# Moving a guard's verdict from behind the last chunk to among the last chunks

### What does this kernel compute?

```python
x = x + conv(gn(x))                      # depthwise 3x3, 5x5, 7x7 on three thirds of 96 channels
x = x + wkv(gn(x))                       # x: 32 x 96 x 56 x 56, gn: group norm, 32 groups

def wkv(x):                              # tokens t = 0..3135, channels c
    k, v, r = x @ Wk.T, x @ Wv.T, x @ Wr.T
    def step((p, q, o), (kt, vt)):       # numerically stable recurrence
        no = max(o, u + kt);  A = exp(o - no);  Bw = exp(u + kt - no)
        y = (A * p + Bw * vt) / (A * q + Bw)
        no2 = max(w + o, kt); A2 = exp(w + o - no2); B2 = exp(kt - no2)
        return (A2 * p + B2 * vt, A2 * q + B2, no2), y
    h = sigmoid(r) * 0.5 * (scan forward + scan backward)
    h = (h - mean(h)) * rsqrt(var(h) + 1e-5) * ln_g + ln_b
    return h @ Wo.T
```

### Which lines change?

The judging is split into three steps that stand in the lists of order. `judge.3` and `flag.3` stand around VectorE's `finish.3.4`, `breaches.3` behind TensorE's `variance.3.5`. Each engine's wait for the flag and its register load become a step `asked.3`, for VectorE, TensorE and SyncE some steps ahead of the end, for ScalarE and GpSimd behind their last step. Only the branch itself stays at the end. One memset (`tick`) goes from `judge` into the guarded program, where a handshake of TensorE and VectorE now precedes the rest; that program isn't run here.

```diff
--- before.py
+++ after.py
@@ -227,7 +227,7 @@
     to.0.0 windows.1.2 windows.1.1 to.0.2 to.0.4 to.0.6 to.0.8 to.0.10 windows.1.0 pixels.2 to.1.0-3 windows.2.2
     to.1.4-6 windows.2.1 to.1.7-8 windows.2.0 to.1.9-11 pixels.3 store.0.0 to.2.0 windows.3.2 store.0.1
     windows.3.1 to.2.1-5 store.0.2-3 to.2.6-9 store.0.4 to.2.10 windows.3.0 store.0.5 to.2.11 store.0.6 to.3.0
-    store.1.0-2 to.3.1-2 store.1.3 to.3.3 store.1.4 to.3.4-10 store.1.5 to.3.11 store.1.6 store.2.0-6 store.3.0-6
+    store.1.0-2 to.3.1-2 store.1.3 to.3.3 store.1.4 to.3.4-10 store.1.5 to.3.11 store.1.6 store.2.0-6 store.3.0-4 asked.3 store.3.5-6
 """
 ACT_ORDER = """
     spread.0.0-3 scale1.0 scales.0 windows.0.0-3 high.0.0 spread.0.4 windows.0.4 high.0.1 windows.0.5 spread.0.5
@@ -256,7 +256,7 @@
     invert.3.4 deviation.2.6 invert.3.5 gates.3 gate.3.0-1 finish.2.5 gate.3.2-6 logs.3 invert.3.6-8 finish.2.6
     invert.3.9 square.3.0 invert.3.10 square.3.1 deviation.3.0 square.3.2 deviation.3.1 invert.3.11 deviation.3.2
     square.3.3 finish.3.0 invert.3.12 deviation.3.3 finish.3.1 square.3.4 invert.3.13 finish.3.2 deviation.3.4
-    square.3.5 finish.3.3 square.3.6 deviation.3.5-6
+    square.3.5 finish.3.3 square.3.6 deviation.3.5-6 asked.3
 """
 POOL_ORDER = """
     shift.0 mask.0.0 low.0.0 mask.0.1 low.0.1 mask.0.2 low.0.2 mask.0.3 shift.1 low.0.3 mask.0.4-5 low.0.4
@@ -268,7 +268,7 @@
     low.3.0 quotient.1.5-8 gate.1.7-8 low.3.1-2 quotient.1.9-10 gate.1.9 quotient.1.11-12 gate.1.10 quotient.1.13
     mask.3.4 quotient.2.0-2 gate.1.11 low.3.3-4 quotient.2.3 gate.1.12-13 mask.3.5 quotient.2.4-5 low.3.5
     quotient.2.6-7 gate.2.7 quotient.2.8 gate.2.8 quotient.2.9 gate.2.9 quotient.2.10 gate.2.10 quotient.2.11-12
-    gate.2.11 quotient.2.13 quotient.3.0 gate.2.12 quotient.3.1 gate.2.13 quotient.3.2-11
+    gate.2.11 quotient.2.13 quotient.3.0 gate.2.12 quotient.3.1 gate.2.13 quotient.3.2-11 asked.3
 """
 PE_ORDER = """
     filler.0.0-9 mean1.0 filler.0.10-11 negated.0 filler.0.12-13 square1.0 filler.0.14-16 scales.0 filler.0.17-27
@@ -301,7 +301,7 @@
     receptance.3.0 residual.2.5 project.2.5 receptance.3.1-6 residual.2.6 project.2.6 residual.3.0 centre.3.0
     residual.3.1-2 centre.3.1 variance.3.0 centre.3.2 variance.3.1-2 project.3.0 centre.3.3 variance.3.3
     project.3.1 centre.3.4 residual.3.3 project.3.2 variance.3.4 project.3.3 centre.3.5-6 project.3.4
-    variance.3.5-6 project.3.5-6
+    variance.3.5 breaches.3 variance.3.6 asked.3 project.3.5-6
 """
 DVE_ORDER = """
     prepare.0.0 split.0.0 stats1.0.0-2 spread.0.0-1 negate1.0 spread.0.2 means1.0 spread.0.3 prepare.0.1 split.0.1
@@ -326,8 +326,8 @@
     weigh.3.3 scan.3.2-3 scaled.2.3 weigh.3.4 sums.3.0-2 scan.3.4 weigh.3.5 scaled.2.4 scan.3.5 sums.3.3-4
     scaled.2.5 weigh.3.6 scan.3.6 sums.3.5 scan.3.7 scaled.2.6 scan.3.8 sums.3.6 scan.3.9 sums.3.7-8 scan.3.10-11
     sums.3.9 join.3.7 scan.3.12 join.3.8-9 sums.3.10-11 scan.3.13 scaled.3.0 join.3.10 sums.3.12 scaled.3.1-2
-    join.3.11 sums.3.13 quotient.3.12 scaled.3.3 join.3.12 quotient.3.13 join.3.13 scaled.3.4 finish.3.4
-    scaled.3.5-6 finish.3.5-6
+    join.3.11 sums.3.13 quotient.3.12 scaled.3.3 join.3.12 quotient.3.13 join.3.13 scaled.3.4 judge.3
+    finish.3.4 flag.3 asked.3 scaled.3.5-6 finish.3.5-6
 """
 
 def preact_conv_wkv(nc, x_win, x_pix, w_taps, mask, wk, wv, wr, wo, ln_g, ln_b, w_decay, u, consts, out):
@@ -477,6 +477,7 @@
         s_viol = sem("s_viol"); s_breach = sem("s_breach"); s_vsum = sem("s_vsum"); s_flag = sem("s_flag")
         s_link = sem("s_link"); s_gz = sem("s_gz"); s_ge = sem("s_ge"); s_glink = sem("s_glink")
         s_efree = sem("s_efree")
+        s_multiplied = sem("s_multiplied"); s_first = sem("s_first")
 
         GUARD_CHUNKS = 2 * NCH
         LINKS = 18
@@ -490,16 +491,18 @@
             if value > 0:
                 eng.wait_ge(s, value)
 
-        def run(eng, work, order, last, guarded_step, guarded_end=None):
-
+        def run(eng, work, order, guarded_start, guarded_step, guarded_end=None):
+
+            asked = []
+
+            def load_flag(_):
+                eng.wait_ge(s_flag, 1)
+                asked.append(eng.value_load(flag[0:1, 0:1], min_val=0, max_val=1))
 
             for name, *at in steps(order):
-                work[name](Image(at[0]), *at[1:])
-            if last:
-                last()
-            eng.wait_ge(s_flag, 1)
-            asked = eng.value_load(flag[0:1, 0:1], min_val=0, max_val=1)
-            with eng.If(asked == 1):
+                (load_flag if name == "asked" else work[name])(Image(at[0]), *at[1:])
+            with eng.If(asked[0] == 1):
+                guarded_start()
                 for n in range(IMAGES, 2 * IMAGES):
                     guarded_step(Image(n, shift=IMAGES))
                 if guarded_end:
@@ -507,6 +510,9 @@
 
 
 
+
+        def after_first_pass(eng):
+            return lambda: eng.wait_ge(s_first, 1)
 
         def backward(n, g):
             return (g < NU) == (n.r % 2 == 0)
@@ -675,7 +681,7 @@
                 sp.dma_start(vecs[:, i:i + 1], column(v)).then_inc(s_vecs, 16)
             sp.dma_start(cst[:, C_EARLY:], consts[:, C_EARLY:]).then_inc(s_late, 16)
             work = {"pixels": load_pixels, "windows": load_windows, "to": lambda c, i: to_channels(sp, c, i), "store": store}
-            run(sp, work, SP_ORDER, None, guarded, guarded_end=lambda: all_stored(2 * IMAGES))
+            run(sp, work, SP_ORDER, after_first_pass(sp), guarded, guarded_end=lambda: all_stored(2 * IMAGES))
             all_stored(IMAGES)
 
 
@@ -821,7 +827,7 @@
                     "gates": gate_table, "gate": chunk_gate, "logs": log_table, "finish": finish, "invert": invert,
                     "to": lambda c, i: to_channels(act, c, i),
                     "square": square, "deviation": deviation}
-            run(act, work, ACT_ORDER, None, guarded)
+            run(act, work, ACT_ORDER, after_first_pass(act), guarded)
 
 
         @block.gpsimd
@@ -893,7 +899,7 @@
 
             work = {"shift": shift, "mask": mask_windows, "low": low_part, "weigh": weigh, "quotient": quotient,
                     "gate": gate}
-            run(pool, work, POOL_ORDER, None, guarded)
+            run(pool, work, POOL_ORDER, after_first_pass(pool), guarded)
 
 
         @block.tensor
@@ -1090,9 +1096,14 @@
                 pe.matmul(v_ps[0:C, 0:C], cen, gwo, start=True, stop=True)
                 pe.matmul(v_ps[0:C, C:C + 1], wnat[:, 0:C], vecs[:, 1:2], start=True, stop=True).then_inc(s_wol_mm, 1)
 
-            def count_breaches():
+            def count_breaches(_):
                 pe.wait_ge(s_viol, 3)
                 pe.matmul(small2[0:1, 0:1], viol[:, 3:4], avg[:, 0:1], start=True, stop=True).then_inc(s_vsum, 1)
+
+            def guarded_start():
+
+                pe.matmul(small2[0:1, 0:1], viol[:, 3:4], avg[:, 0:1], start=True, stop=True).then_inc(s_multiplied, 1)
+                pe.wait_ge(s_first, 1)
 
             def guarded(n):
                 mean1(n)
@@ -1123,8 +1134,8 @@
                     "convolve": convolve, "filler": filler_early, "filler_s": filler_after_scales,
                     "filler_b": filler_after_bounds, "parts": channel_parts, "mean2": mean2, "square2": square2, "bias": bias_and_bounds, "keys": keys,
                     "values": values, "receptance": receptance, "centre": centre, "variance": variance,
-                    "residual": residual, "project": project_out}
-            run(pe, work, PE_ORDER, count_breaches, guarded)
+                    "residual": residual, "project": project_out, "breaches": count_breaches}
+            run(pe, work, PE_ORDER, guarded_start, guarded)
 
 
         @block.vector
@@ -1391,10 +1402,9 @@
                 wait(dve, s_out[slot], 16 * used)
                 dve.scalar_tensor_tensor(to, o, wob[:, 0:1], x1, ALU.add, ALU.add).then_inc(s_fin, 1)
 
-            def judge():
+            def judge(_):
 
                 dve.wait_ge(s_worst, IMAGES)
-                dve.memset(tick[:, :], 0.0).then_inc(s_efree, 1)
                 dve.tensor_scalar(viol[:, 0:1], worst[:, 0:1], -K_LIMIT, None, ALU.add)
                 dve.scalar_tensor_tensor(viol[:, 1:2], vecs[:, 3:4], -1.0, vecs[:, 3:4], ALU.mult, ALU.max)
                 dve.tensor_scalar(viol[:, 2:3], worst[:, 1:2], -V_LIMIT, None, ALU.add).then_inc(s_viol, 1)
@@ -1405,8 +1415,17 @@
                 dve.tensor_reduce(viol[:, 3:4], viol[:, 0:3], AX_X, ALU.max).then_inc(s_breach, 1)
                 dve.wait_ge(s_breach, 1)
                 dve.tensor_scalar(viol[:, 3:4], viol[:, 3:4], 0.0, None, ALU.is_gt).then_inc(s_viol, 1)
+
+            def raise_flag(_):
                 dve.wait_ge(s_vsum, 1)
                 dve.tensor_scalar(flag[:, :], small2[0:1, 0:1], 0.0, None, ALU.is_gt).then_inc(s_flag, 1)
+
+            def guarded_start():
+
+                dve.wait_ge(s_multiplied, 1)
+                dve.memset(tick[:, :], 0.0).then_inc(s_efree, 1)
+                dve.wait_ge(s_efree, 1)
```

(6 more changed lines are left out.)

### Where does the old version spend its time?

One profiled execution on the slowest core, in us unless ns is written; L12 is line 12 of the kernel. 1 busy time (PEld: TensorE's weight loads), 2 busy tenths in 40 slices (PEclk: granted clock), 3 DMA queues, 4 the chain that ended last, 5 costly groups with the idle time before them and its releaser, 6 DMA issues. The chain is left out here.

```text
span 324.6 us, 5148 instructions; the slowest of 8 cores (320.3 to 324.6 us)
## 1 busy us (share of the span) xinstructions
PE 282.8 (87%) x1600; PEld 169.1 (52%) x1600; DVE 282.9 (87%) x442; ACT 219.9 (68%) x409; POOL 167.6 (52%) x191
## 2 busy tenths in 40 slices
PE   5799999999949899989999999999999976828870
PEld 5589995676745556557746544556332322303320
DVE  4775353999999999999999999999999999979962
ACT  4269546664964956876889587386977687654960
POOL 0044463571468794876877595554396652061100
PEclk9789999999956999999999999999999999678996
DMA  6952345003550030322220110122000100000121
GB/s 163 314 159 66 116 118 187 3 25 114 169 174 3 0 98 0 106 61 60 54 89 0 36 42 1 48 80 84 15 21 21 43 25 19 21 21 0 43 64 50
DMA packets 14913, 22.02 MB, mean 68 GB/s; under 512 B 2336, under 2 KB 11552, under 8 KB 14880
## 3 DMA queue, kind: packets, MB, share of 16 engines
q1 hardware_dynamic: 14064, 21.03, 22.0%
q10 hardware_dynamic: 816, 0.60, 0.7%
HBM read 12.00 MB, written 4.82 MB: 52 GB/s over the span
## 5 line engine op out<-in xcount | busy, mean ns | idle before, releaser
L1344 DVE TENSOR_TENSOR_SCAN states<-decay_ps,states,terms 96x448 f32<-96x448 f32 x96 | 104.0, 1128 | 0.8
L1011 PE MATMUL conv_ps<-planes,wmat_hi 128*128 128x196 f16 x576 | 80.4, 253 | 0.6 <-POOL planes L855 0.6
L1011 PE MATMUL conv_ps<-planes,wmat_lo 128*128 128x196 f16 x288 | 72.8, 253 | 0.0
L1354 DVE SCALAR_TENSOR_TENSOR states<-terms,eu,states 96x896 f32<-96x896 f32 x56 | 63.4, 1156 | 0.1
L1011 PEld LDWEIGHTS conv_ps<-planes,wmat_hi 128*128 128x128 f16 x576 | 53.7, 99 | 18.8 <-issue 17.6
L874 POOL TENSOR_TENSOR yfirst<-states 96x448 f32<-96x448 f32 x28 | 33.7, 1212 | 43.7 <-ACT states L764 23.5
L876 POOL TENSOR_TENSOR states<-states 96x448 f32<-96x448 f32 x26 | 33.5, 1291 | 33.9 <-ACT states L764 33.9
L1017 PE MATMUL k_ps<-ring,wg 96*96 96x448 f32 x88 | 43.9, 582 | 2.9 <-ACT th L756 2.5
L1017 PE MATMUL v_ps<-ring,wg 96*96 96x448 f32 x80 | 43.0, 620 | 1.7 <-DVE terms L1324 1.2
L762 ACT ACTIVATE states<-states 96x448 f32<-96x448 f32 x56 | 31.7, 566 | 7.6 <-DVE states L1354 7.6
L855 POOL TENSOR_TENSOR planes<-xwin,planes 128x496 f16<-128x496 f32 (+2 forms) x24 | 28.2, 1182 | 12.3 <-ACT planes L729 12.1
(11 more groups left out here) (140 smaller groups left out, 437.5 us busy)
## 6 DMA issues: line engine op xcount, KB each, us to landing
xpix<-in_pix_dram SPq DMA_DIRECT2D x12, 392.0 KB, 5.2
out_dram<-res SPq DMA_DIRECT2D x28, 168.0 KB, 1.9
ring<-xpix SPq DMA_DIRECT2D x42, 98.0 KB
xwin<-in_win_dram SPq DMA_DIRECT2D x4, 496.0 KB, 3.9
xwin<-in_win_dram SPq DMA_DIRECT2D x4, 480.0 KB, 4.3
xwin<-in_win_dram SPq DMA_DIRECT2D x4, 464.0 KB, 4.7
ring<-xpix ACTq DMA_DIRECT2D x6, 98.0 KB
terms<-in_taps_dram SPq DMA_DIRECT2D x1, 320.0 KB, 9.3
```

Source lines behind the costliest of these rows:

```text
L1011: last = pe.matmul(conv_ps[t % 2][:, side * PLANE:(side + 1) * PLANE], tap, view[:, bh:bh + BI, bw:bw + BJ], start=(at == 0), stop=(at == ...
L1344: dve.tensor_tensor_scan(state[:, buf(n, g), skip:size], aw.broadcast_to([C, size - skip]), pixels(term, n, g, 1, skip), first, ALU.mult, ...
L1354: dve.scalar_tensor_tensor(both, pixels(terms, n, g, pair=True), eu[:, 0:1], both, ALU.mult, ALU.add).then_inc(s_sums, 1)
```

### What were the times without the change?

| | before |
|---|---|
| time, median of 3 | 326.57 us (324.95 to 328.22) |
| span of the profiled execution, slowest core (core 2) | 324.6 us |
| spans of the 8 cores | 320.3 to 324.6 us |
| median span of cores 0 to 3, of cores 4 to 7 | 321.5, 321.7 us |
| busy PE, DVE | 282.8 us, 282.9 us (87% each) |
| busy ACT, POOL | 219.9 us (68%), 167.6 us (52%) |
| end of the last busy instruction (`flag`), core 2 | 318.93 us (starts 318.79, takes 0.14) |

### What happened to the run time?

New time over old: 0.9911, so faster.

The changed kernel takes 323.97 us (median of 9 runs) beside 327.63 us for the kernel before (median of 9). The ratio is 0.9911, 95% interval 0.9885 to 0.9937: about 2.9 us less, between 2.1 and 3.8. It is taken over executions in the faster of the chip's two states, so it is not the ratio of the two medians, which lie 3.66 us apart.

What follows compares the result with a forecast made beforehand. Some 4 us from branch to end were to stay behind the last finish. Savings of 1.2 (verdict), 0.9 (load) and 0.8 us (spread branches), about 2.9 us off 326.57, gave 323.7 us, range 321.3 to 325.5.

Steps and rivals of the forecast that it cites:

- The verdict and the load leave the end: Behind the last finish: 1.2 us of judging, counting and flag, plus 0.9 us of register load, move into idle time.
- They fit in idle time: VectorE's gaps among the last chunks, 1.34 us before the finish and 1.26 us before the scaling, hold judging, flag and load.
- The engines branch at different times: At the program's end: engines branch at different times, as soon as their last work is handed out, saving 0.8 us.
- What bounds the end afterwards: Behind the last finish, near 317.5 us, some 4 us from branch to end remain, now beside the last store.
- The way to a slower time: Register loads drain VectorE and TensorE in mid-chunk, 1.5 us each, branch outlasts load saved: 328 us; slower by over 1% 0.03.

### Why was the prediction right, and which of its steps were not?

The kernel became 2.9 us faster (ratio 0.9911, 0.9885 to 0.9937), as forecast (2.9 us, 323.7 us), and the time measured, 323.97 us, lies in the range of 321.3 to 325.5 us. That it came this near is in part luck: by the end of the program, which can be read to a tenth of a us, the change is worth 3.54 us, two of the sum's terms missed in opposite directions, and the 326.57 us from which the forecast set out lie 1.06 us below the later median of 9 runs. The main cause is that nothing is left in line behind the last output instruction except the last store. Before, judging, counting, flag, register load and branch stood in a row there, 6.85 us from that instruction's end to the end of the program on the mean of 8 cores; after, 3.31 us. The 3.54 us are what the interval of the time allows (2.1 to 3.8 us), and no other stretch is needed to explain it: the last chunks take as long as before (6.66 to 6.73 us from the scaling of chunk 4 to the last finish on all 8 cores, in both kernels).

- **The verdict and the load leave the end.** Predicted: 1.2 us for the verdict and 0.9 for the load, 2.1 together. In the trace before, the last finish ends at 317.75 us, the flag at 318.93 us, and the branches begin at 319.8 us: 2.05 us on the slowest core. With the verdict and the loads early, but all engines made to branch at the same moment behind the last finish, the tail was 5.06 us, so these two bring 6.85 - 5.06 = 1.8 us. The rest of the 2.05 is what TensorE's branch took longer there, 4.67 us and not 4.41. Right in kind, and 0.3 us too large.
- **They fit in idle time.** Right. VectorE's load took 0.70 us on core 0 and delayed one scaling by some 0.3 us (its input was ready at 316.46 us, it began at 316.78 us), but the next scaling waited for ScalarE anyhow, and the last finish came 6.66 us behind the scaling of chunk 4, as before the change.
- **The engines branch at different times.** Mis-sized: predicted 0.8 us, measured 1.75 us (tail 5.06 us with all branches together, 3.31 us with each engine branching when its own work is handed out). Only the earlier start was in the sum: TensorE's branch begins 1.73 us ahead of the end of the last finish. Left out was that its length isn't fixed: 4.41 us before the change and 4.67 us in the kernel that branches together, 3.62 us in the changed one. Whether the other engines' branches at the same moment lengthen it, or its own later start, was not separated. With both, TensorE arrives at the end of the block 2.00 us behind the last finish in place of 4.78 us; the tail gained less than these 2.78 us, since the last store then bounds it.
- **What bounds the end afterwards.** This step failed. The prediction kept a branch of some 4 us in line behind the last finish, beside a store that was done 1.6 us behind it. In the changed kernel TensorE arrives at the end of the block 2.00 us behind the last finish, VectorE 2.47 and SyncE, which waits for the last store, 3.07. The store is last because it takes longer while branches are under way: it lands 2.6 to 3.0 us after its issue, and 1.9 to 2.1 us both in the kernel before, where the branches start as it lands, and in a kernel without register loads, branch and guarded program, where SyncE arrives 2.26 us behind the finish, earlier than VectorE does in the changed kernel. The forecast time did not suffer from it: 2.9 us would leave a tail of 6.85 - 2.9 = 3.95 us, the tail came out 0.64 us shorter, and the interval of the time is too wide to tell the two apart.
- **The way to a slower time** (the loads drain VectorE and TensorE in mid-chunk by 1.5 us each) did not come about: the loads took 0.49 us on TensorE and 0.54 to 0.70 us on VectorE, and the last chunks kept their 6.66 us.

With the loads alone put back at the end the tail was 4.04 us, so 0.73 of the 3.54 us are the early load. Without register loads, branch and guarded program it was 2.50 us, so the guard still costs 0.81 us at the end where it cost 4.35 before, and the change took four fifths of what there was to gain. With the last store alone left out it was 3.01 us, since VectorE's branch is the next limit.

The Trainium skill, page Runtime: NRT & Kernel Launch, section Instruction fetch mechanics, says that a taken branch whose target is outside the two pages at hand makes the sequencer wait for a DMA fetch of the target's page. The trace agrees: behind the branches of the kernel before, seven packets of the queues marked instruction run, and in the kernel without the guarded program none behind the last finish on any core. DMA of core 2 before the change, 318.9 to 324.6 us (kind: packets, MB, share of 16 engines):

```profile
q14 instruction: 6, 0.05, 3.0%
q8 instruction: 1, 0.02, 2.1%
```

The single one on q8 took 2.1% of 16 times 5.7 us, 1.9 us. The runs show that the store takes longer when branches are under way: 2.6 to 3.0 us with the branches spread, 4.3 to 4.7 us with all five starting within 0.4 us of it, 1.9 to 2.1 us with none near. That the fetches lie in its way on the DMA engines is a reading of this and not shown; which packet held up which was not separated. What the rates show is that the core's total DMA rate is not the limit: the store's last packets come late, at a small part of it. First core 0 with all branches together, from 316.7 us in slices of 0.15 us, last store issued at 317.4 us and landed 4.5 us later; then core 0 without the guarded program, from 316.91 us, last store issued at 317.6 us and landed 1.9 us later:

```profile
GB/s 0 0 0 0 72 299 239 335 168 36 155 367 263 215 126 67 79 12 36 24 12 12 0 12 24 0 12 24 0 79 12 0 0 0 55 0 0 0 0 0
```

```profile
GB/s 0 0 0 263 239 275 299 72 0 0 227 275 251 299 96 0 0 0 0 0 0 0 0 0 0 0 0 0 0 0 0 0 0 0 0 0 0 0 0 0
```

In the first, most bytes have moved by about 319.1 us, and for 2 us more they trickle at mostly 12 to 36 GB/s. In the second there is no such trickle.

### What carries over to other kernels?

A check whose inputs are complete early belongs in the idle time of the last chunks, load of the register included, and only the branch at the end; price what stays by where each engine's sequencer arrives, not by busy time, which shows nothing there. The branch over the guarded program, to its arrival, cost TensorE, VectorE and ScalarE 3 to 4.5 us before the change, mean of 8 cores (SyncE and GpSimd under 1 us), and it slowed a store in flight; whether that grows with the length of the code was not measured. So let every engine take it as soon as its own work is handed out (worth 1.75 us here, as much as moving verdict and load), and never wait for a common event just ahead of it. Then look for the next limit: here the last store's landing, with VectorE's branch done 0.6 us ahead of it.

### What did the runs show of the hardware that was not expected?

- A branch that goes over the long program takes 45 to 72 ns in the records of four engines, but 3.5 to 4.8 us in that of TensorE. VectorE and ScalarE lose their time behind the record: VectorE's branch at 319.9 us before the change, its arrival at 323.5 us. GpSimd arrives 0.4 us and SyncE 0.7 to 0.8 us after their branches. The Trainium skill, page Advanced Engine Details and Errata, section Control Flow Timing, has about 108 ns for a compare-and-branch; the records of four engines are below it, and no engine here went over the program in that time.
- Branches slow a store in flight: 168 KB, 1.9 to 2.1 us from issue to landing with no branch near, 2.6 to 3.0 us with TensorE, VectorE and ScalarE ahead of it, 4.3 to 4.7 us with all five starting within 0.4 us of it. In the changed kernel the issue on SyncE itself took 0.58 to 1.11 us in place of 0.32, about half of the delay; in the kernel with the branches together it took 0.32 us. Why is open.
- The flag's load from SBUF into a register took 0.47 to 0.54 us on every engine before the change. In the changed kernel VectorE's still took 0.54 us on the odd cores but 0.66 to 0.70 us on the even ones, and 0.89 to 0.90 us on the even ones with the loads put back behind the last finish. VectorE's own flag write just ahead of it is not the reason: it stood as near before the change (0.54 us on all cores) and 3.7 us away in the kernel with the loads put back. Why is open. Some 0.2 to 0.3 us of register work follow the load before the engine goes on.
